# Causal attention on one core: cycles of four steps instead of two, value products four steps behind, exponential per head

## The edit

A cycle has four steps: rows and columns of four steps in turn, then the shift and the out that fall into the cycle, then the value products of the four steps of the cycle before. The ring of the rows has four banks instead of three. The columns have three banks of one head each, instead of two of two heads each, and ScalarE takes the exponential head by head. `b_probs` has eight slots instead of four. The places of the copies, outs and some buffers follow from this.

```diff
-    NPROB, NCOL, NRING = 4, 2, 3
-    LAG = 2
+    GROUP = 4
+    NPROB, NCOL, NRING = 2 * GROUP, 3, 4
+    NUNIT = NSTEP * HPAIR
+    LAG = GROUP
...
-    turn_at = {m + 2: jp for m, jp in copy_at.items()}
+    turn_at = {m + GROUP: jp for m, jp in copy_at.items()}
...
+    for first in range(0, NSTEP, GROUP):
+        of_group = range(first, first + GROUP)
+        pair_order += [("row", m, h) for m in of_group for h in range(HPAIR)]
+        pair_order += [("shift", m, shift_at[m][0]) for m in of_group if m in shift_at]
+        pair_order += [("out", m, turn_at[m][0]) for m in of_group if m in turn_at]
...
-        p_cols = s.enter_context(nc.psum_tensor("b_p_cols", [P, NCOL, HPAIR, BW], F32))
+        p_cols = s.enter_context(nc.psum_tensor("b_p_cols", [P, NCOL, BW], F32))
...
-                        act.wait_ge(cols_ready, n * NSTEP + m + 1)
                         act.wait_ge(probs_free, n * NSTEP + m + 1)
-                        act.activation(probs[:, q, :, 0:w], p_cols[:, m % NCOL, :, 0:w], ACT.Exp, scale=SCALE).then_inc(probs_ready, 1)
+                        for h in range(HPAIR):
+                            u = m * HPAIR + h
+                            act.wait_ge(cols_ready, n * NUNIT + u + 1)
+                            act.activation(probs[:, q, h, 0:w], p_cols[:, u % NCOL, 0:w], ACT.Exp, scale=SCALE).then_inc(probs_ready, 1)
...
-                    if not (is_first(n) and m < NCOL):
-                        pe.wait_ge(probs_ready, n * NSTEP + m - NCOL + 1)
                     for h in range(HPAIR):
-                        mm = pe.matmul(p_cols[:, m % NCOL, h, 0:BW - d], k_stack[i][h][0:NROW, kt * P:(kt + 1) * P],
-                                       q_stack[i][h][0:NROW, j * BW + d:(j + 1) * BW], start=True, stop=True)
-                    mm.then_inc(cols_ready, 1)
+                        u = m * HPAIR + h
+                        if u >= NCOL:
+                            pe.wait_ge(probs_ready, n * NUNIT + u - NCOL + 1)
+                        elif not is_first(n):
+                            same = max(e for e in range(NUNIT) if e % NCOL == u)
+                            pe.wait_ge(probs_ready, n * NUNIT - NUNIT + same + 1)
+                        pe.matmul(p_cols[:, u % NCOL, 0:BW - d], k_stack[i][h][0:NROW, kt * P:(kt + 1) * P],
+                                       q_stack[i][h][0:NROW, j * BW + d:(j + 1) * BW], start=True, stop=True).then_inc(cols_ready, 1)
...
-                    for m in range(0, NSTEP, 2):
-                        rows_ahead(m)
-                        scores(n, i, m)
-                        scores(n, i, m + 1)
-                        if m in shift_at and not skipped(n, "shift", m):
-                            j, ahead = shift_at[m]
-                            wait_ring(n, "shift", m)
-                            turn_shift(n + 1 if ahead else n, j, bank("shift", m))
-                        rows_ahead(m + 1)
...
-                        for before in (m - LAG, m - LAG + 1):
...
+                    for first in range(0, NSTEP, GROUP):
+                        of_group = range(first, first + GROUP)
+                        for m in of_group:
+                            rows_ahead(m)
+                            scores(n, i, m)
+                        for m in of_group:
+                            if m in shift_at and not skipped(n, "shift", m):
+                                wait_ring(n, "shift", m)
+                                turn_shift(n + 1 if shift_at[m][1] else n, shift_at[m][0], bank("shift", m))
+                        for m in of_group:
+                            if m in turn_at and not skipped(n, "out", m):
+                                j, behind = turn_at[m]
+                                wait_ring(n, "out", m)
+                                turn_out(n - 1 if behind else n, j, bank("out", m))
+                        for m in of_group:
+                            if m - LAG >= 0:
+                                products(n, i, m - LAG)
```

More of the change, by code:

```diff
@@ L551, in stage_attention @@
     assert len(row_steps) == NSTEP and last_step == LAST_STEP
-    NPROB, NCOL, NRING = 4, 2, 3
-    LAG = 2
-    assert NSTEP % NPROB == 0 and NSTEP % NCOL == 0
+    GROUP = 4
+    NPROB, NCOL, NRING = 2 * GROUP, 3, 4
+    NUNIT = NSTEP * HPAIR
+    LAG = GROUP
+    assert NSTEP % NPROB == 0
     max_at = {(last_step[j] - LEAD) % NSTEP: (j, j < 2) for j in range(NB)}
@@ L558, in stage_attention @@
     copy_at = {(last_step[j] + LAG) % NSTEP: (j, j == NB - 1) for j in range(NB)}
-    turn_at = {m + 2: jp for m, jp in copy_at.items()}
+    turn_at = {m + GROUP: jp for m, jp in copy_at.items()}
     assert max(shift_at) + 1 < NSTEP and max(turn_at) + 1 < NSTEP
-    assert all(m % 2 == 0 for m in shift_at) and all(m % 2 == 1 for m in turn_at)
+    assert all(m % GROUP == GROUP - 2 for m in shift_at) and all(m % GROUP == GROUP - 1 for m in turn_at)
+    assert all(m % GROUP == GROUP - 1 for m in last_step)
     pair_order = []
-    for m in range(0, NSTEP, 2):
[L564 to L569, removed]
+    for first in range(0, NSTEP, GROUP):
[3 more added lines that the diff above has]
+        pair_order += [("out", m, turn_at[m][0]) for m in of_group if m in turn_at]
     pair_order.append(("out", NSTEP, NB - 1))
@@ L578, in stage_attention @@
         k_stack = [pair0.k_stack, [sb(f"b_k_stack1{h}", [P, T], F32R) for h in range(HPAIR)]]
-        v_pair = [pair0.v_pair, sb("b_v_pair1", [P, NT, HPAIR, HV])]
+        v_end = pair0.v_pair_at + 4 * NT * HPAIR * HV
+        v_pair = [pair0.v_pair, nc.alloc_sbuf_tensor_at("b_v_pair1", [P, NT, HPAIR, HV], F32, offset=v_end)]
+        out_t = nc.alloc_sbuf_tensor_at("b_out_t", [P, 2, BW], F32, offset=v_end + 4 * NT * HPAIR * HV)
+        recip = nc.alloc_sbuf_tensor_at("b_recip", [P, BT, HPAIR, 1], F32, offset=v_end + 4 * NT * HPAIR * HV + 8 * BW)
         probs = sb("b_probs", [P, NPROB, HPAIR, BW])
@@ L582, in stage_attention @@
         part_max, neg_max, shift, shift_t = pair0.part_max, pair0.neg_max, pair0.shift, pair0.shift_t
-        out_t = sb("b_out_t", [P, 2, BW])
-        recip = sb("b_recip", [P, BT, HPAIR, 1])
         assert nc.sbuf_base <= pair0.v_pair_at
         p_ring = s.enter_context(nc.psum_tensor("b_p_ring", [P, NRING, BW], F32))
-        p_cols = s.enter_context(nc.psum_tensor("b_p_cols", [P, NCOL, HPAIR, BW], F32))
+        p_cols = s.enter_context(nc.psum_tensor("b_p_cols", [P, NCOL, BW], F32))
         p_out = s.enter_context(nc.psum_tensor("b_p_out", [P, BW], F32))
@@ L652, in pair @@
                     for m in DIAGONAL:
-                        pool.wait_ge(probs_ready, n * NSTEP + m + 1)
+                        pool.wait_ge(probs_ready, n * NUNIT + (m + 1) * HPAIR)
                         pool.sem_inc(mask_order, 1)
@@ L873, in products @@
                     else:
-                        pe.wait_ge(probs_ready, n * NSTEP + m + 1)
+                        pe.wait_ge(probs_ready, n * NUNIT + (m + 1) * HPAIR)
                     for h in range(HPAIR):
@@ L900, in rows_ahead @@
                             rows_unit(n + 1 if ahead else n, 1 - i if ahead else i, (m + LEAD) % NSTEP, h, bank("row", m, h))
-                    for m in range(0, NSTEP, 2):
-                        rows_ahead(m)
-                        scores(n, i, m)
-                        scores(n, i, m + 1)
-                        if m in shift_at and not skipped(n, "shift", m):
-                            j, ahead = shift_at[m]
-                            wait_ring(n, "shift", m)
-                            turn_shift(n + 1 if ahead else n, j, bank("shift", m))
-                        rows_ahead(m + 1)
[L911 to L914, removed]
-                        for before in (m - LAG, m - LAG + 1):
-                            if before >= 0:
-                                products(n, i, before)
+                    for first in range(0, NSTEP, GROUP):
[15 more added lines that the diff above has]
+                                products(n, i, m - LAG)
                             elif not is_first(n):
-                                products(n - 1, 1 - i, NSTEP + before)
+                                products(n - 1, 1 - i, NSTEP + m - LAG)
                 all_pairs(pe, pair)
```

## The program it belongs to

```python
qkv = jnp.einsum('bsd,od->bso', x, w_project)            # x: (1, 2048, 512), layer-normed
q, k, v = ...                                             # 16 heads, 32 channels each
att = jnp.einsum('bhqd,bhkd->bhqk', q, k) / math.sqrt(HEAD_DIM)
att = jnp.where(causal[None, None, :, :], jnp.float32(-1e9), att)
att = jax.nn.softmax(att, axis=-1)
out = jnp.einsum('bhqk,bhkd->bhqd', att, v)
```

## Where the time went without the edit

| what | value |
|---|---|
| time, median of 3 runs (lowest to highest) | 3155.61 us (3148.34 to 3158.35) |
| profiled execution: time, span | 3153.54 us, 3151.8 us |
| whole span: TensorE, VectorE, ScalarE, GpSimd busy | 96%, 66%, 50%, 27% |
| attention pairs, 171.40 to 747.60 us: TensorE matmuls busy | 568.62 of 576.20 us |
| the same stretch: VectorE, ScalarE, GpSimd busy | 372.57, 288.93, 62.33 us |
| the same stretch: granted TensorE clock | 1.00 |

### Profiler output for the unedited kernel

How to read it: one execution, slowest core, us unless ns; L and a number is a source line. 1 busy time by engine, 2 the same in 40 slices (tenths; PEclk the granted TensorE clock), 3 DMA queues, 4 the chain that set the end, 5 groups by cost and what they waited for, 6 DMA issues and landing times. The chain is left out here.

```text
span 3151.8 us, 62365 instructions
## 1 busy us (share of the span) xinstructions
PE 3018.4 (96%) x15602; PEld 2389.3 (76%) x15603; DVE 2064.9 (66%) x3863; ACT 1580.5 (50%) x2084; POOL 864.8 (27%) x774
## 2 busy tenths in 40 slices
PE   8999999999899999999999969988999999999998
PEld 6755555555688899999999954436888999999997
DVE  5466666663677566666666658997775566666665
ACT  3244444444411466566665648744124556566664
POOL 0011110000011333333333323442113344433333
PEclk9999999999999999999999989998999999999999
DMA  6421122220311577767777550024016777777674
GB/s 202 129 58 42 42 51 54 56 71 1 128 41 53 144 178 178 169 166 176 180 181 173 118 151 14 27 67 141 31 49 172 180 180 180 173 180 175 170 178 78
DMA packets 140045, 373.49 MB, mean 119 GB/s; under 512 B 21920, under 2 KB 24736, under 8 KB 136352
## 3 DMA queue, kind: packets, MB, share of 16 engines
q1 hardware_dynamic: 87776, 245.58, 25.0%
q0 software_dynamic: 52160, 126.61, 21.4%
HBM read 274.84 MB, written 97.29 MB: 118 GB/s over the span
## 5 line engine op out<-in xcount | busy, mean ns | idle before, releaser
L2010 DVE TENSOR_TENSOR first_lo<-first_raw,first_hi x228 | 553.1, 2426 | 104.1 <-ACT first_hi L1948 104.1
L1948 ACT ACTIVATE first_hi<-first_raw x228 | 461.4, 2024 | 29.8 <-DMA first_raw<-in_expert_weights_dram 12.0
L740 ACT ACTIVATE b_probs<-b_p_cols 128x1024 f32<-128x1024 f32 (+1 forms) x320 | 269.2, 893 | 286.7 <-PE b_p_cols L860 285.6
L2003 DVE TENSOR_TENSOR g_hidden<-g_gate,g_p_up 128x352 f32<-128x352 f32 x230 | 119.9, 521 | 444.1 <-PE g_p_up L2077 444.1
L1959 ACT ACTIVATE g_y<-g_p_y,first_rows_in 128x512 f32<-128x512 f32 x230 | 158.1, 688 | 339.6 <-PE g_p_y L2093 339.6
L2075 PE MATMUL g_p_gate<-first_hi,first_rows_hi 128*128 (+1 forms) x920 | 316.7, 344 | 4.4 <-DVEq L2026 4.4
L1895 POOL DMA_INDIRECT mixed_rows<-g_y,first_ids_out x118 | 187.1, 1585 | 454.4 <-ACT g_y L1959 292.2
L773 DVE TENSOR_REDUCE b_part_max<-b_p_ring 128x1 f32<-128x512 f32 x362 | 232.5, 686 | 117.9 <-PE b_p_ring L845 116.1
L2076 PE MATMUL g_p_gate<-first_lo,first_rows_hi 128*128 (+1 forms) x920 | 298.6, 325 | 0.0
L1895 POOL DMA_INDIRECT out_dram<-g_y,first_ids_out x112 | 181.7, 1622 | 424.7 <-ACT g_y L1959 301.4
L2077 PE MATMUL g_p_gate<-first_hi,first_rows_lo 128*128 (+1 forms) x920 | 297.4, 323 | 0.0
(11 more groups left out here) (386 smaller groups left out, 6462.1 us busy)
## 6 DMA issues: line engine op xcount, KB each, us to landing
first_raw<-in_expert_weights_dram SPq DMA_DIRECT2D x248, 544.0 KB, 8.0
qk_hi<-a_hi SPq DMA_DIRECT2D x32, 256.0 KB, 2.6
qk_lo<-a_lo SPq DMA_DIRECT2D x32, 256.0 KB, 3.0
xn_rows<-f_xn SPq DMA_DIRECT2D x8, 1024.0 KB, 8.2
b_q_stack<-qk_hi SPq DMA_DIRECT2D x28, 256.0 KB
b_k_stack<-qk_hi SPq DMA_DIRECT2D x28, 256.0 KB
first_raw<-in_expert_weights_dram SPq DMA_DIRECT2D x2, 2176.0 KB, 8.6
resid<-in_x_dram SPq DMA_DIRECT2D x4, 1024.0 KB, 12.2
```

Of the source, the lines that this page charges most:

```text
L740: act.activation(probs[:, q, :, 0:w], p_cols[:, m % NCOL, :, 0:w], ACT.Exp, scale=SCALE).then_inc(probs_ready, 1)
L1948: act.activation(hi[:, bass.ds(place, PIECE)], raw[:, bass.ds(source, PIECE)], ACT.Copy).then_inc(split_hi_ready, 1)
L2010: v.tensor_tensor(lo[:, bass.ds(place, PIECE)], raw[:, bass.ds(source, PIECE)], hi[:, bass.ds(place, PIECE)].bitcast(F32), ALU.subtract).t ...
```

## Measured

The edit cost 2.1% of the run time.

The changed kernel takes 3223.39 us (median of 4, 3212.94 to 3228.33) against 3154.76 us before: a ratio of 1.0208, 95% interval 1.0186 to 1.023, 69 us slower. That is outside the predicted range of 3145 to 3190 us.

A forecast was written before the change was run, and what follows sets the result against it. TensorE was taken as the bound in the attention pairs. Per pair, 5.7 us of waits less 1.9 from changeovers and some 0.9 replaced gave 2.9, 23 us for eight pairs, taken as 17: 3172 us, range 3145 to 3190.

The forecast's parts named there:

- Changing between value products and the other matmuls: TensorE in the attention pairs: about 0.19 us per cycle; 80 of 160 changeovers go, 15 us less.
- The shift (the turning of the row maxima by TensorE) waits for VectorE: Four cycles of ten per pair: bank free near 4.4 us, TensorE ready at 3.2 to 3.9; 4.3 us waiting per pair.
- Rows and columns outrun VectorE and the exponentials: Attention pairs: matmuls get ahead of VectorE and of exponentials of 0.6 us per head, three banks; 1.4 us per pair.
- The sum of all waits: Per attention pair: 5.7 us of new waiting; net 2.9, 23 us for eight pairs, taken as 17 for partial overlap.
- the waits of before: Attention pairs: waits of this kind already in the old kernel, some 0.9 us per pair, are replaced by the new.
- The strongest case for the other side: Attention: waits mostly hidden under weight loads and matmuls, a third left; about 3144 us; faster by over 0.3% given 0.24.

## Looking back

### Why the time came out as it did, and where the prediction failed

The main cause of the 69 us is the place of one 8 KB transfer behind the loads of the next pair. With only that transfer sent ahead of the twelve loads, the changed kernel took 3177.22 us instead of 3223.39: 46 us of the 69. The change moved the last value product of a pair from the second step of the next one to the fourth. The loads wait for it, the maxima of the third query block wait behind the loads (11.2 us from the issue of their store to the issue of the next part), and the columns that need them (the transposed scores of that block) still come at step 12. Before, that chain took 16.9 us to its last issue and the columns came 19.1 us after the first load; after, they were due at 14.5 us and came at 18.7. In each of seven pairs TensorE stood still for about 4 us and then worked at half the clock, for some 6 us on the average: with the transfer ahead, its idle time in the attention fell by 28.8 us and its busy time, for the same matmuls, by 21.6 us. Most of the rest of the loss is the wait of the shifts for VectorE and what hung on it: with the shifts also moved behind the value products the kernel took 3156.5 us, another 20.7 us less.

Point by point:

- Changing between value products and the other matmuls costs about 0.19 us per cycle, so that 80 cycles fewer give back 15 us, 1.9 per pair. A full cycle bears out the mechanism, with somewhat more: four steps took 7.61 us once no wait stood in them (in the kernel with the transfer ahead of the loads and with shifts and outs behind the value products), against 7.88 for two cycles before: 0.27 us. Over a whole middle pair of that kernel only 1.2 us were won (72.2 against 73.4); what took the rest is not shown.
- The shift (the turning of the row maxima by TensorE) waits for VectorE, since it takes the bank of the fifth row unit (one head's rows of a step), which VectorE releases near 4.4 us after the first row. Right, to 0.1 us in the cycle looked at: 4.30 was measured. The sum was too large. 4.3 us of waiting per pair had been set down, and the direct idle time was 11.5 us in all, 1.4 per pair: in that cycle, on the diagonal, TensorE was ready 3.5 us after the first row, where 3.2 had been worked out, and waited 0.78 us. With the shift moved behind the value products the time fell by 2.6 us per pair, which is more than the idle time in front of the shift.
- Rows and columns outrun VectorE and the exponentials by 1.4 us per pair. Direct idle time of the matmuls for a column bank was 2.7 us in all. The larger cost of three one-head column banks is in the last pair, which the sum does not treat apart: in the changed kernel with cycles of two its cycles take 3.53 us where they took 2.99. In that kernel and in the three with the late transfer out of the way the last pair is 6 to 8 us longer than before.
- The sum of all waits, 5.7 us per pair, less what the changeovers and the waits of before give back: 2.9 per pair, 23 us in all, taken as 17. This is the step that failed. The sum has only the waits between TensorE, VectorE and ScalarE. It puts the transfer that the lag of four steps delays at nothing, where it cost 28.6 us of idle time in seven waits, and it counts a wait as its idle time only, though the lower clock behind the waits cost about as much again: 26 us over the attention. With the transfer moved ahead, what the sum did describe came to 1.0066 of the time before, 20 us, near the 17 that were forecast. This nearness is partly luck: 7.5 of those 20 us lie in the last pair, which the sum does not treat apart, and the six middle pairs are 1.6 us longer each (75.0 against 73.4), where 2.9 had been worked out.
- The strongest case for the other side, that most of the waits are hidden and the changeovers' gain stands: 3144 us. This figure does not follow from the prediction's terms: a third of 5.7 us per pair is 15 us, as much as the changeovers give back, and with the 7 us of replaced waits that makes 3148. No variant reached either. With the transfer ahead and shifts and outs behind the value products the kernel took 3154.22 us, ratio 0.9997 (0.9983 to 1.001). In its trace the six middle pairs are 1.2 us shorter each, 7 us, and the last pair is 7.7 us longer.

Not settled: why cycles of two with the new banks have two stops of 2.2 and 3.5 us where the pair loop turns (instruction packets arrive there, which is no more than a coincidence in time so far), and how the 20.7 us of the moved shifts divide. The profiled executions show 11.6 us of them in the attention, about half idle time (18.4 to 12.2 us) and half busy time (577.2 to 571.8 us), but the one with the shifts moved was the slowest of its ten and lost nearly 7 us to a low clock in the first 20 us, where the other lost none.

### What to carry to other kernels

When a change moves work to a later step, follow everything that its completion releases, down to the transfers, and ask of each small transfer behind a large one when its result is wanted; the kernel before issued its last part 2.2 us ahead of the columns that needed it, the part took some 1.8 us, and its waits showed only 0.2 us for it. Send what is needed soonest first, and do not issue it behind loads that are needed much later. Price an idle stretch of TensorE at its length and at what the clock takes behind it, and look at the first and last pass of a loop by themselves: a ring that is deep enough in the middle may be too short where the other work is missing.

### What the hardware showed that was not expected

- Behind 4.6 us with almost no matmul work TensorE was granted half of its clock for about 10 us of full work (0.50 over 6.1 us, 0.53 over the next 4.2): matmuls of 512 columns took 0.43 us each instead of 0.235. In seven waits of about 4 us each this raised their price by three quarters: taking the waits away saved 28.8 us of idle time and 21.6 us of busy time. "TensorE: Matmul & The Clock Gate" in the Trainium skill, section "Wait — 56ns, not 53.3ns?", gives 426.7 ns from start to start at 512 columns for the throttled clock; the 0.43 us here agree.
- A short wait need not cost clock. After a wait of 0.78 us in front of a shift, at 536.50 us, the 16 value-product records took 5.28 us in the changed kernel, with a granted clock of 0.68; after 0.77 us at the same place the kernel with the transfer ahead took 3.58 us for them, at 1.00. What made the difference is not shown.
- An 8 KB store to DRAM took 11.2 us to land behind twelve loads of 256 KB, while the queue moved about 213 GB/s, and 1.4 us when it was issued ahead of them.
